# Routing roots by logarithm and exponential, routing steps at fixed items, and an older image's copies sent first

### What is the reference?

```python
x = x + y @ wo.T                                   # after causal attention
flat = _rmsnorm(x, ln2_w).reshape(-1, Cx)          # v * rsqrt(mean(v*v) + 1e-6) * w
probs = softmax(flat @ router_w.T, axis=-1)
tp, ti = top_k(probs, 2)
tp = tp / (sum(tp, axis=-1) + 1e-09)
...
for e in range(8):
    hh = silu(flat @ w1[e].T) * (flat @ w3[e].T)
    out = out + weights[:, e:e + 1] * (hh @ w2[e].T)
return x + out
```

### What was edited?

The root is ScalarE's: `rstd = exp(-0.5 * ln(square_sum / 64 + 1e-6))`; the Newton steps on GpSimd and VectorE's `mean`, `halved` and `guess` are gone, with their constants. Each routing step has a fixed item (`ROUTE_AT`), the fp16 copies (`high`) moved from behind `exp` to behind `place`. GpSimd's `route` is cut in three: `scale`, `split_copies` and `send`. In a turn it now runs `scale` of the image before, then `send` of the image before that one, then `split_up`, then `split_copies`. At the end the two last images follow one another in the same way.

```diff
+ROUTED = """power logit best gap mark mark_max first rest best2 mark2 mark2_weigh mark2_max second both
+    counts offsets base sum share plus pick place weight1 weight2 slots slot_step rows""".split()
+ROUTE_ACTS = "square log root exp exp2 high0 high1".split()
+ROUTE_POOLS = "scaled flat based low".split()
+ROUTE = """square power root logit best gap exp mark mark_max first rest best2 exp2 mark2 mark2_weigh
+    mark2_max second both rank counts offsets places base sum share plus pick place high weight1 weight2 slots
+    slot_step rows""".split()
+ROUTE_AT = dict(zip(ROUTE, [0, 1, 1, 8, 9, 10, 10] + list(range(11, 16)) + [15] + list(range(16, 22)) +
+                    [22, 22, 22] + list(range(23, 29)) + list(range(29, 35))))
 def routing_order(order):
+    of_ranks = [("route", x) for x in ("counts", "offsets", "places")]
+    ranked, mixed, item = [], [], -1
     for x in order:
+        if x[0] in SHARED_KINDS or x[0] == "max":
             mixed += ranked
             ranked = []
         mixed.append(x)
         if x[0] != "max":
             continue
-        if pause:
-            pause -= 1
-        elif steps:
-            step = steps.pop(0)
-            mixed.append((step, 0) if step == "rank" else ("route", step))
-            pause = step in ("square", "guess", "exp2")
...
+        item += 1
+        for y in ROUTE:
+            if ROUTE_AT[y] == item and ("route", y) not in of_ranks:
+                mixed.append((y, 0) if y == "rank" else ("route", y))
+                ranked = of_ranks if y == "rank" else ranked
     return mixed
...
         @block.gpsimd
-            def route(m, rows, tiles):
-                pool.wait_ge(routed, done(m, "guess"))
-                pool.tensor_tensor(of(half), of(mean), of(one_half), ALU.mult).then_inc(route_pools, 1)
-                after("half")
-                for a in range(3):
...
+            def scale(m, rows, tiles):
+                pool.wait_ge(route_acts, act_done(m, "root"))
+                pool.tensor_tensor(rstd_scaled[0:rows, 0:tiles], rstd[0:rows, 0:tiles], x_scale[0:rows, 0:tiles],
+                                   ALU.mult).then_inc(route_pools, 1)
+                pool.wait_ge(route_pools, pool_done(m, "scaled"))
                 x = xt[m.slot][0:rows, 0:tiles, 0:D]
...
                 pool.tensor_tensor(f, x, to_all(rstd_scaled, rows, tiles, D), ALU.mult).then_inc(route_pools, 1)
...
                 pool.tensor_tensor(first, first, x, ALU.add).then_inc(route_pools, 1)
+            def split_copies(m, rows, tiles):
                 pool.wait_ge(route_acts, act_done(m, "high1"))
...
                 pool.tensor_tensor(c[:, :, :, D:2 * D], f, c[:, :, :, 0:D], ALU.subtract).then_inc(route_pools, 1)
-                after("low")
+            def send(m, rows, tiles):
+                pool.wait_ge(route_pools, pool_done(m, "low"))
                 pool.wait_ge(routed, done(m, "rows"))
...
             def turn(i, k, alone):
                 now, _, later, _, before = turn_images(i, k)
+                if not alone:
+                    scale(before, P, TILES)
+                    if copied_before(before):
+                        send(Image(i, k - 2), P, TILES)
                 split_up(later, now.times(len(SHARED), PROLOGUE_SHARED))
                 if not alone:
-                    route(before, P, TILES)
+                    split_copies(before, P, TILES)
...
-            route(END, P, TILES)
-            route(LAST, images, 1)
+            scale(END, P, TILES)
+            send(Image(images // 2, -2), P, TILES)
+            split_copies(END, P, TILES)
+            send(END, P, TILES)
+            scale(LAST, images, 1)
+            split_copies(LAST, images, 1)
+            send(LAST, images, 1)
...
         @block.scalar
+                elif step == "root":
+                    act.wait_ge(routed, done(m, "power"))
+                    act.activation(root_log[0:rows, 0:tiles], square_sum[0:rows, 0:tiles], ACT.Ln, scale=1.0 / D,
+                                   bias=chip.v("rms_eps")[0:rows]).then_inc(route_acts, 1)
+                    act.wait_ge(route_acts, act_done(m, "log"))
+                    act.activation(rstd[0:rows, 0:tiles], root_log[0:rows, 0:tiles], ACT.Exp, scale=-0.5)\
+                       .then_inc(route_acts, 1)
...
         @block.vector
-                elif step == "mean":
...
-                elif step == "halved":
...
-                elif step == "guess":
...
                 elif step == "logit":
-                    dve.wait_ge(route_pools, pool_done(m, "root_3"))
+                    dve.wait_ge(route_acts, act_done(m, "root"))
```

More of the change, by code:

```diff
@@ L942, in attention_order @@
         ("denominators", 2), ("project_v", 0), ("norm", 2), ("output", 2)]
[L948 to L957, removed]
+ROUTED = """power logit best gap mark mark_max first rest best2 mark2 mark2_weigh mark2_max second both
[7 more added lines that the diff above has]
+                    [22, 22, 22] + list(range(23, 29)) + list(range(29, 35))))
 def routing_order(order):
-    steps, ranked, mixed, pause = list(ROUTE), [], [], 0
+    of_ranks = [("route", x) for x in ("counts", "offsets", "places")]
+    ranked, mixed, item = [], [], -1
     for x in order:
-        if ranked and x[0] in SHARED_KINDS:
+        if x[0] in SHARED_KINDS or x[0] == "max":
             mixed += ranked
@@ L971, in routing_order @@
             continue
-        mixed += ranked
-        ranked = []
-        if pause:
-            pause -= 1
-        elif steps:
-            step = steps.pop(0)
-            mixed.append((step, 0) if step == "rank" else ("route", step))
-            pause = step in ("square", "guess", "exp2")
-            if step == "rank":
-                ranked = [("route", steps.pop(0)) for _ in range(3)]
-    assert not steps and not ranked
+        item += 1
[3 more added lines that the diff above has]
+                ranked = of_ranks if y == "rank" else ranked
     return mixed
@@ L1061, in attend @@
         squares, x_flat = sb("squares", TILES * D), sb("x_flat", TILES * D)
-        (square_sum, mean, half, halved, factor, rstd, rstd_scaled, best, best2, e2, mark_max, weight_sum) = (
-            sb(x, TILES) for x in "square_sum mean half halved factor rstd rstd_scaled best best2 e2 mark_max weight_sum".split())
+        (square_sum, root_log, rstd, rstd_scaled, best, best2, e2, mark_max, weight_sum) = (
+            sb(x, TILES) for x in "square_sum root_log rstd rstd_scaled best best2 e2 mark_max weight_sum".split())
         (logit, gap, e_gap, mark, rest_gap, places) = (
             sb(x, TILES * NE) for x in "logit gap e_gap mark rest_gap places".split())
-        root_guess = sb("root_guess", TILES, I32)
-        one_half, three_halves, x_scale = (sb(x, TILES) for x in ("one_half", "three_halves", "x_scale"))
+        x_scale = sb("x_scale", TILES)
         passed = sb("passed", 2)
@@ L1106, in attend @@
         routed, route_acts, route_pools = sem("routed"), sem("route_acts"), sem("route_pools")
-        NSPLIT, NSHIFT, SHIFT_DMAS, N_CLEARED = 5, 5, 2 * 16, 18
+        NSPLIT, NSHIFT, SHIFT_DMAS, N_CLEARED = 5, 5, 2 * 16, 15
         END, LAST = Image(images // 2, -1), Image(images // 2, 0)
@@ L1278, in _ @@
             pool.memset(maxima[:, :], -3e38).then_inc(cleared, 1)
-            pool.memset(root_guess[:, :], ROOT_BITS).then_inc(cleared, 1)
             pool.memset(both[:, :], 0.0).then_inc(cleared, 1)
-            for ap, x in ((one_half, 0.5), (three_halves, 1.5), (x_scale, X_SCALE), (passed, 0.0)):
+            for ap, x in ((x_scale, X_SCALE), (passed, 0.0)):
                 pool.memset(ap[:, :], x).then_inc(cleared, 1)
@@ L1535, in route @@
                                       AX_X, ALU.add).then_inc(routed, 1)
-                elif step == "mean":
-                    after("power")
-                    dve.tensor_scalar(of(mean), of(square_sum), 1.0 / D, RMS_EPS, ALU.mult, ALU.add).then_inc(routed, 1)
-                elif step == "halved":
-                    after("mean")
-                    dve.tensor_scalar(of(halved).bitcast(I32), of(mean).bitcast(I32), 1, None, ALU.logical_shift_right)\
-                       .then_inc(routed, 1)
-                elif step == "guess":
-                    after("halved")
-                    dve.tensor_tensor(of(rstd).bitcast(I32), of(root_guess), of(halved).bitcast(I32), ALU.subtract)\
-                       .then_inc(routed, 1)
                 elif step == "logit":
-                    dve.wait_ge(route_pools, pool_done(m, "root_3"))
+                    dve.wait_ge(route_acts, act_done(m, "root"))
                     dve.tensor_tensor(lg, xt[m.slot][0:rows, 0:tiles, D:XL], all_experts(rstd), ALU.mult)\
```

### Where does the old version spend its time?

One profiled execution on the slowest core, in us unless ns is written; L12 is line 12 of the kernel. 1 busy time (PEld: TensorE's weight loads), 2 busy tenths in 40 slices (PEclk: granted clock), 3 DMA queues, 4 the chain that ended last, 5 costly groups with the idle time before them and its releaser, 6 DMA issues. The chain is left out here.

```text
span 4520.5 us, 62875 instructions
## 1 busy us (share of the span) xinstructions
PE 3080.6 (68%) x18225; PEld 1645.4 (36%) x18225; DVE 2331.7 (52%) x4204; ACT 1317.5 (29%) x2210; POOL 1684.6 (37%) x1993
## 2 busy tenths in 40 slices
PE   1466665555776768777776777686876728988880
PEld 1233233332333333333333333333333316656650
DVE  3355654332765556566665655565655634333333
ACT  0132233341233223233332322232332214333330
POOL 0000000002235353444444443535344447777770
PEclk9787786665887777787788877777777759898885
DMA  3454442544423233232323232322323223333337
GB/s 63 100 105 108 101 102 95 143 120 93 72 49 71 50 65 59 60 65 60 65 59 64 58 65 44 69 51 65 59 59 65 46 66 93 92 92 93 91 85 297
DMA packets 321968, 368.34 MB, mean 81 GB/s; under 512 B 85279, under 2 KB 253908, under 8 KB 318533
## 3 DMA queue, kind: packets, MB, share of 16 engines
q1 hardware_dynamic: 277185, 322.81, 32.0%
q0 software_dynamic: 33856, 34.20, 2.6%
q10 hardware_dynamic: 10788, 9.82, 0.7%
HBM read 207.23 MB, written 121.45 MB: 73 GB/s over the span
## 5 line engine op out<-in xcount | busy, mean ns | idle before, releaser
L1480 DVE TENSOR_REDUCE a_maxima<-psum 128x1 f32<-128x512 f32 (+4 forms) x1353 | 856.0, 645 | 441.9 <-PE psum L1755 221.3
L1426 ACT ACTIVATE a_probs<-psum 128x516 f32<-128x516 f32 (+5 forms) x1152 | 632.7, 596 | 1124.4 <-PE psum L1778 660.2
L1751 PE MATMUL psum<-a_split 96*128 96x512 bf16 (+3 forms) x1584 | 557.9, 396 | 466.4 <-DVE a_maxima L1480 459.9
L2058 POOL DMA_INDIRECT scratch_slots<-e_outs,e_x x544 | 533.7, 981 | 147.0 <-issue 125.3
L1348 POOL DMA_INDIRECT scratch_sorted<-a_copies,a_to_row x514 | 498.6, 970 | 163.8 <-issue 163.8
L1778 PE MATMUL psum<-a_biased 99*128 99x258 bf16 (+5 forms) x2304 | 513.5, 332 | 14.0 <-issue 14.0
L1751 PEld LDWEIGHTS psum<-a_split 96*128 96x128 bf16 x1584 | 160.8, 107 | 960.6 <-DVE a_maxima L1480 721.6
L1796 PE MATMUL psum<-a_probs,a_values 128*32 128x258 f32 (+4 forms) x4608 | 449.2, 465 | 0.1
L1345 POOL TENSOR_TENSOR a_passed<-a_passed 128x1 f32<-128x1 f32 x33 | 6.4, 194 | 1051.3 <-DVE a_to_row L1644 1051.3
L1275 POOL MEMSET a_values<- 128x512 f32 x2 | 1.1, 526 | 976.8 <-POOLq L129 976.8
L1778 PEld LDWEIGHTS psum<-a_biased 99*128 99x128 bf16 (+1 forms) x2304 | 258.4, 117 | 196.9 <-issue 134.4
(11 more groups left out here) (285 smaller groups left out, 4620.1 us busy)
## 6 DMA issues: line engine op xcount, KB each, us to landing
pixels<-x SPq DMA_DIRECT2D x224, 190.8 KB
a_biased<-a_split SPq DMA_DIRECT2D x33, 1154.2 KB, 8.2
a_split<-scratch_parts SPq DMA_DIRECT2D x204, 128.2 KB, 4.9
e_up<-scratch_up SPq DMA_DIRECT2D x138, 170.0 KB
scratch_parts<-a_parts SPq DMA_DIRECT2D x34, 577.1 KB, 4.2
e_x<-scratch_sorted SPq DMA_DIRECT2D x138, 132.0 KB
scratch_zh<-n_rows SPq DMA_DIRECT2D x33, 544.0 KB, 6.1
a_zh<-scratch_zh SPq DMA_DIRECT2D x33, 544.0 KB, 3.9
```

The costliest lines, as they stand in the source:

```text
L1426: act.activation(pr[(2 * x + half) % RING][0:keys, :, 0:n], psum[0:keys, b:b + 2, 0:n], ACT.Exp, scale=HD ** -0.5)\
L1480: dve.tensor_reduce(to, got, AX_X, ALU.max).then_inc(max_taken, 1)
L1751: ins = pe.matmul(bank[b][:, a * n:(a + 1) * n], x[0:SPLIT, h + a, P * tile:P * (tile + 1)], x[0:SPLIT, NH + (h + a) // 2, first:first + n ...
L2058: pool.indirect_dma_start(dram["slots"], bass.IndirectOffsetOnAxis(slots[r][:, a, :], 0), outs[r][:, a * D:(a + 1) * D], None, bounds_chec ...
```

### What were the times without the change?

| | before |
|---|---|
| time, median of 3 runs (lowest, highest) | 4510.43 us (4486.71, 4532.7) |
| profiled execution: its time, its span | 4522.35 us, 4520.5 us |
| PE busy | 3080.6 us, 68% |
| DVE busy | 2331.7 us, 52% |
| POOL busy | 1684.6 us, 37% |
| ACT busy | 1317.5 us, 29% |
| mean granted TensorE clock | 0.77 of full speed |

### What was expected?

VectorE and GpSimd were taken to bound a turn together. The rotation 10.6 us later in thirty turns gave 318 us; less Newton steps of two last images, 310 us was taken: 4820 us, range 4690 to 4930 us.

### Faster or slower?

Change in run time: +5.3%.

The changed kernel takes 4748.74 us (4727.42 to 4756.73), the kernel before 4501.3 us in the same comparison: ratio 1.0532, 95% interval 1.0464 to 1.0601, so it is slower by about 247 us. The profiled execution has a span of 4744.4 us (before: 4520.5).

The account below looks back on a forecast made before the run.

Parts of the forecast that it names:

- What bounds a turn.: In a turn of attend: VectorE and GpSimd bound it together; VectorE stands 14.40 us at the logit until the last Newton step.
- The wait moves one item down.: In VectorE's order: the logit's wait goes; the first rotation, one item behind, waits for two split operations, now behind the sends.
- The root at 7.3 us after the turn's start: ScalarE, turn from 2437.0: power by 2441.3, two table loads of 1.28 us, some 0.4 us for activations; root at 2444.3.
- Scale 2.6 us, sends and two operations of the split 24.8 us: GpSimd behind the root: scale ends at 2446.9, then first send to the split's second operation ends at 2471.7.
- The rotation 10.6 us later: VectorE's first rotation of a turn: 2471.7 in place of 2461.09; thirty turns with an older image to send make 318 us.
- What follows it is unchanged work.: From the first rotation to the turn's end: the work stays the same, so no time was added or taken off.
- forecast loss of 310 us: Whole kernel: 318 us from thirty later rotations, less about 4 us for each of the last two images, taken as 310 us.
- The way to a faster kernel that the prediction named: First rotation not behind the sends, because they issue much faster: 14.40 us go in 31 turns, 446 us; about 4065 us.

### Why was the prediction right, and what its sum left out?

The main cause of the measured 1.0532 (4501.3 to 4748.74 us) is the place of the 16 sends, the indirect DMAs that scatter an image's token copies. GpSimd takes 20.3 us to issue them, and in the changed kernel they stand ahead of the split of a later image (`split_up`), on whose second operation VectorE's first rotation of a turn (`turn` 0, the write of `by_cos`) waits. With the split moved ahead of the scale and the sends, and nothing else altered, the kernel took 3998.16 us, 0.8873 of the kernel before.

- **What bounds a turn.** The prediction said that VectorE and GpSimd bound a turn, one image of `attend`, together: the logit waits for the last Newton step, behind sends and split. That holds. With the sends back in the place they had before, and only the root on ScalarE and the fixed items kept, the kernel took 4136.06 us, where the kernel before took 4507.93.
- **The wait moves one item down.** The prediction said that the logit's wait would go and the first rotation's would come, longer. In the trace, 285.2 us of the logit's wait in 30 turns became 663.0 us of the rotation's in 29.
- **The root at 7.3 us after the turn's start.** The scale, which follows it, began at 6.3 us on average, so this term was 1.0 us too long. Two loads of 1.28 us were counted in series behind the power (the sum of squares); the first runs while ScalarE would wait for the power anyway. With Identity in place of the logarithm, and so no load, the rotation came only 1.4 us earlier and the time was 4733.57 us. On the loads, the page ScalarE: Activation LUTs of the Trainium skill (section Table sets: the hidden batching unit) says that a logarithm followed by an exponential takes one load, as one set holds both. The trace differs: it has 33 loads ahead of the logarithm and 33 ahead of the exponential, 1283 ns each.
- **Scale 2.6 us, sends and two operations of the split 24.8 us.** Measured 2.5 us and 25.0 us. With only 8 of the 16 sends ahead of the split the rotation came 9.9 us earlier and the kernel took 4422.69 us: the loss goes with the number of sends.
- **The rotation 10.6 us later.** In the 30 turns with sends it came 34.3 us after the turn's start in place of 23.9, 10.4 us later (over all 31 turns 33.6 in place of 23.6). This was the main term, and it was right.
- **"What follows it is unchanged work."** This is the mis-sized term: a change that was put at nothing. The work is nearly unchanged (VectorE is busy for 36.2 us in that part of a turn, before 36.8), but it took 51.4 us in place of 53.7. Over 30 turns that is 69 us, which makes of the forecast loss of 310 us one of 241 us; measured were 247 us.

Where those 2.3 us come from is told only in part. Behind the rotation TensorE was busy for 42.9 us a turn against 46.3 before, for the same matmuls, at a mean granted clock of 0.85 against 0.81. The kernel before shows the same tie by itself, where every turn has the same list of instructions. Two of its turns from the rotation to the end (window, its length, then busy us of PE, PEld, DVE, ACT and POOL, granted clock, DMA share, GB/s):

```profile
2461.09:2515.69 54.60, 47.64 (x318) 22.19 (x319) 37.15 (x82) 17.69 (x37) 13.07 (x14) 0.78 0.26 43
2539.64:2590.39 50.75, 42.11 (x318) 20.41 (x319) 36.84 (x82) 17.69 (x37) 12.86 (x14) 0.90 0.28 46
```

A line through its 31 turns gives 51.9 us at the changed kernel's clock (an estimate), which would be 1.8 of the 2.3 us. In the fastest version, the one with the split first, the clock there was 0.94, TensorE's busy time 39.5 us and the stretch 47.9 us. The order of the kernels by that clock is nearly the order by that stretch; the one with the sends back in their old place is off it (0.85, 53.1 us). So the clock goes with the shorter stretch; no run sets the clock alone, so that it causes the difference is not shown, nor why it was higher. The later rotation is not what shortens it: with 8 of the 16 sends ahead of the split it came at the same moment as before, and the rest still took 50.3 us.

The way to a faster kernel that the prediction named, without the rotation behind the sends, is real, but by order and not by faster sends: one takes 0.97 us in the kernel before and 0.96 us in the changed one. With the split first it gave 3998 us, more than the 446 us that were put on it. These 446 us were 31 times a wait of 14.40 us at the logit, and that was one turn's: over the 31 turns it was 4.5 to 16.8 us, 9.3 in the mean. Where it was 4.5 us, VectorE had spent the time in its three small steps `mean`, `halved` and `guess` instead (5.20, 1.81 and 1.70 us in one turn, last section), and these go as well. Together the rotation came 11.7 us earlier than in the kernel before, at 11.9 us, and what follows it shrank from 53.7 to 47.9 us.

### What carries over to other kernels?

On an engine that works through a fixed list, first ask which of its items another engine waits for, and put those first; a batch that no engine waits for in that turn, like the 16 scatters here, goes behind them, even if its data is long ready. With all else of the change in place, the scatters of the image before took the kernel to 0.8873 of its time behind the awaited split and to 1.0532 ahead of it. When a wait is taken away, read the next wait in the same engine's order, and sum up what now stands before its releaser.

### What did the runs show of the hardware?

TensorE's granted clock fell while it was at work, and not only in a wait. A table by windows of the kernel before (window, its length, then busy us of PE, PEld, DVE, ACT and POOL, granted clock, DMA share, GB/s):

```profile
2452.00:2456.00 4.00, 0.00 (x0) 0.00 (x0) 0.00 (x0) 0.00 (x0) 3.92 (x3) 0.50 0.00 0
...
2476.00:2480.00 4.00, 4.00 (x40) 1.91 (x39) 3.42 (x9) 1.90 (x5) 0.00 (x0) 1.00 0.17 51
2480.00:2484.00 4.00, 2.90 (x23) 1.30 (x21) 3.76 (x12) 1.48 (x3) 0.00 (x0) 1.00 0.00 0
2484.00:2488.00 4.00, 3.31 (x8) 1.44 (x9) 1.98 (x6) 0.00 (x0) 0.00 (x0) 0.65 0.00 0
2488.00:2492.00 4.00, 3.77 (x21) 1.28 (x18) 2.94 (x4) 1.35 (x3) 0.00 (x0) 0.50 0.00 0
2492.00:2496.00 4.00, 3.88 (x21) 2.34 (x21) 3.31 (x11) 0.84 (x2) 0.00 (x0) 0.50 0.00 0
2496.00:2500.00 4.00, 3.64 (x18) 0.97 (x15) 1.97 (x6) 1.20 (x3) 0.00 (x0) 0.50 0.00 0
```

In the wait the granted clock is 0.50, which is 1.2 of 2.4 GHz. At 2476 to 2484 us it is 2.4 GHz, with TensorE busy for 4.00 and then 2.90 of 4 us; it falls in the window after that, and from 2488 to 2500 us TensorE runs at 1.2 GHz while it is busy for 94% of the time.

A VectorE instruction on 128x8 elements can last until a large one of GpSimd beside it ends. VectorE in the kernel before, one turn later, timeline:

```profile
2523.67 5.20 DVE L1538 TENSOR_SCALAR a_mean<-a_square_sum 128x8 f32<-128x8 f32 x1
...
2529.25 1.81 DVE L1541 TENSOR_SCALAR a_halved<-a_mean 128x8 int32<-128x8 int32 x1
...
2531.44 1.70 DVE L1545 TENSOR_TENSOR a_rstd<-a_root_guess,a_halved 128x8 int32<-128x8 int32 x1
```

GpSimd in the same stretch, timeline:

```profile
2524.16 2.37 POOL L1294 TENSOR_TENSOR a_qk<-a_by_cos,a_by_sin 96x1026 f32<-96x1026 f32 x1
2526.48 2.35 POOL L1297 TENSOR_TENSOR a_parts<-a_by_cos,a_by_sin 96x1026 bf16<-96x1026 f32 x1
2528.91 2.12 POOL L1299 TENSOR_TENSOR a_rest<-a_qk,a_parts 96x1026 f32<-96x1026 f32 x1
2530.99 2.13 POOL L1300 TENSOR_TENSOR a_parts<-a_qk,a_parts 96x1026 bf16<-96x1026 f32 x1
```

The mean ends at 2528.87 us, 0.04 us behind the split's second operation (2528.83), and the next two steps end 0.03 and 0.02 us behind its third and fourth. Of the 33 means in this kernel 14 took 2.27 to 5.24 us, and each of them ended 0.04 us behind that second operation; the other 19, nearly all beside sends, took 0.14 to 0.41 us. The page SBUF — State Buffer of the Trainium skill (section Who interferes with whom) says that a `tensor_scalar` can take the ports that VectorE shares with GpSimd, and that the later of two such instructions is blocked until the earlier has ended. The ends of these rows agree with that; but the mean outlasted two operations of GpSimd, and not one, and its row starts 0.49 us ahead of the first.
